# A three-stage audio block on one core: the attention loop begun after 8 of 32 sequences' statistics, with the rest of the y chunks made inside it

## The chip, the cores and the metric

The kernel runs on one core of one Trainium2 chip. The metric is the device time of one execution in microseconds, the median of several runs. TensorE (PE), VectorE (DVE), ScalarE (ACT), GpSimd (POOL) and the DMA queue of SyncE (SP) run their own instruction streams in order and meet at semaphores.

## What is computed

The input is 32 sequences of 125 steps with 24 features. Everything is float32.

```python
frames = concat(x[:, i:i + 121] for i in range(5))            # 32 x 121 x 120
h = relu(frames @ W.T + b)                                     # 32 x 121 x 128
y = gamma * (h - mean(h, (0, 1))) * rsqrt(var(h, (0, 1)) + eps) + beta
h = y + attention(layernorm(y))       # 8 heads of 16, q and k through relu, scores / sum(k), softmax, Wo, bo
h = h + ffn(layernorm(h))             # 16 experts, best 4 of each token, hidden 512, plus 2 shared experts
```

The mean and variance of the first normalisation run over all sequences and steps, so y begins only when all of h is there. The layernorm runs over the 128 features of one token, so the statistics of a sequence need that sequence alone.

## The kernel before

Work goes in sequences b (0 to 31) and, in some stages, in chunks c of four sequences (`CB = 4`, `NCH = 8` chunks).

**The front.** L530 and L838 make h in eight chunks, DVE takes statistics. Then the y stage: for each chunk ACT applies the normalisation into one of two buffers (`yt`, L850), PE turns it with four transposes (L545) into PSUM bank 2 or 3, ACT copies it out to `y_all` (L854), and DVE takes `bn_stats` of each of the four sequences (L1020). A chunk's copy comes after the next chunk's `yt` in ACT's order. After all eight chunks DVE joins the statistics of all 32 sequences in seven small instructions (`join_stats`, L1005 to L1016), ACT makes the reciprocal deviation from them with Ln and Exp (L858, L860), then copies the output bias (L863, L865), with PE's three small products for it (L550, L551, L553) around. POOL waits for both, then runs 32 times `normalise(b)` (L455, writes the layernormed rows) and `add_bias(b)` (L460); before b = 24 it runs `bias_of_shared` (L479 to L485), whose last instruction adds a bias to all expert biases in one 128x2048 operation.

**The loop.** PE, ACT and DVE each run a hand-ordered `slot(i)`. Sequence b passes through the slots: in slot b + 4 PE transposes its rows (L633), ACT copies them (`xlnt`, L928) and PE makes k, q (L683, L684) and v (L699); in slot b + 5 ACT applies relu to k and q (L910, L912) and PE makes the sums of k (L678) and the scores (L717); DVE takes the maxima (L1152) and scales them (L1160) in its slot b + 4, after it made `krec` (L1237) in slot b + 3; ACT makes eight exponentials (L880), four in its slot b + 6 and four first thing in slot b + 7; PE transposes them (L690, L735) and multiplies with v (L640, L655), and so on to the second normalisation (`join`, L1038 to L1046, every fourth slot; L1167 from DVE's slot 10 on) and the gating, which begins at slot 14.

**Behind the loop.** DVE numbers the rows of each expert in groups of four sequences (L1094 makes `ids_u`), POOL writes them to DRAM in 128 scatters (L473), PE meanwhile runs the shared experts (L608, L621), then the 136 tiles of the routed experts (L786, L795, L805) follow, and the sums.

## Time and profile before

| what | us |
|---|---|
| median of 3 runs | 644.29 (642.4 to 646.98) |
| profiled execution, its own time | 643.73 |
| its span | 641.9 |
| y stage, first `yt` to POOL's first `normalise` | 23.0 to 38.8 |
| loop, first transpose on PE to last row ids' group before the tail | 39.8 to 246 |
| scatters on POOL end, tiles begin on PE | 329 and 333.5 |

1.8 us lie outside the span. In the profile an instruction stands with its start and length in us; what stands in brackets is the idle time of its engine before it and what ended that. PE is busy for 92% of the span, ACT 63%, DVE 58%, POOL 53%. The granted clock of TensorE is 1.00 when it is 2.4 GHz and 0.50 when it is 1.2 GHz.

### The profile page before, as it was taken

To read this page: it belongs to the slowest core of one execution; us is meant where nothing else is said; L and a number is where in the kernel's file an instruction comes from. 1 tells how busy PE (TensorE), PEld (TensorE's weight loads), DVE (VectorE), ACT (ScalarE), POOL (GpSimd) and SP (SyncE) were. 2 spreads that over 40 slices of the span, in tenths; PEclk is the share of its full clock that TensorE was granted. 3 is DMA by queue.
4 is the path that set the end of the run, shared out by engine and by line. 5 is a ranking of instruction groups with operands and counts; after the bars stand their busy time and mean duration, and the time that the engine had idled before them with its cause. 6 is when DMAs were issued, how large, how long until landed. Compare 5 with 4: busy or idle time off the path is not lost.

```text
span 641.9 us, 18139 instructions
## 1 busy us (share of the span) xinstructions
PE 592.1 (92%) x4896; PEld 499.2 (78%) x4897; DVE 374.4 (58%) x1242; ACT 404.5 (63%) x1209; POOL 339.3 (53%) x404
## 2 busy tenths in 40 slices
PE   3669899999989879999999999999999999999997
PEld 1447677777777556777779999999999999999962
DVE  1535767888888734291315555565555555556496
ACT  2638989999999754434335555555555555555580
POOL 0059930033777776787734544444544444444593
PEclk9757979989999989999999999999999999999999
DMA  8993000000111111132113222222222222627444
GB/s 176 336 263 129 1 2 3 2 17 23 49 48 50 48 47 39 43 81 70 48 40 81 68 66 69 62 69 64 69 66 66 66 66 63 192 66 217 138 129 124
DMA packets 54464, 52.23 MB, mean 81 GB/s; under 512 B 11697, under 2 KB 43850, under 8 KB 54234
## 3 DMA queue, kind: packets, MB, share of 16 engines
q1 hardware_dynamic: 26338, 26.41, 15.0%
q0 software_dynamic: 10496, 16.95, 9.0%
q10 hardware_dynamic: 17559, 8.00, 5.4%
q8 instruction: 35, 0.57, 0.4%
q14 instruction: 36, 0.29, 0.2%
HBM read 32.42 MB, written 21.00 MB: 83 GB/s over the span
## 4 chain that ended last, share of the span: by engine, by line
PE 59%; ACT 18%; POOL 10%; issue 8%; DMA 3%; DVE 1%; SPq 1%; ACTq 0%; POOLq 0%; DVEq 0%
PE ps L795 20%; PE ps L805 19%; POOL ordered L473 9%; ACT w_flat L880 9%; PE ps L786 3%; PE ps L608 2%; PE ps L826 2%; PE ps L621 2%; DMA w_flat<-xT 2%; ACT w_flat L888 2%; ACT q_t L912 2%; PE ps L717 1%; ACT o_t L919 1%; PE ps L545 1%; ACT xlnt L928 1%
## 5 line engine op out<-in xcount | busy, mean ns | idle before, releaser
L962 ACT ACTIVATE hg_t<-ps,w_flat 128x128 f32<-128x128 f32 x544 | 155.6, 369 | 125.0 <-PE ps L795 125.0
L510 POOL DMA_INDIRECT results<-pad_v,xg x136 | 132.3, 973 | 149.2 <-DVE pad_v L1335 146.1
L473 POOL DMA_INDIRECT ordered<-store,slot_u x128 | 134.1, 1048 | 38.6 <-issue 34.6
L795 PE MATMUL ps<-w_flat 128*128 128x128 f32 x1088 | 149.6, 280 | 0.1
L805 PE MATMUL ps<-w_all,hg_t 128*128 x1088 | 143.9, 275 | 0.7 <-ACT hg_t L962 0.7
L1316 DVE COPY w_flat<-w_all 128x644 f32 x136 | 89.1, 655 | 82.9 <-issue 82.9
L795 PEld LDWEIGHTS ps<-w_flat 128*128 128x128 f32 x1088 | 131.8, 191 | 4.9 <-issue 0.2
L805 PEld LDWEIGHTS ps<-w_all,hg_t 128*128 128x128 f32 x1088 | 132.4, 192 | 1.0 <-issue 1.0
L880 ACT ACTIVATE w_flat<-ps,top_s,krec 121x121 f32<-121x121 f32 x256 | 96.0, 485 | 1.6 <-DVE top_s L1160 1.6
L870 ACT ACTIVATE act_t<-ps,cols_sb 128x484 f32<-128x484 f32 x64 | 40.9, 666 | 38.9 <-PE ps L608 33.9
L621 PEld LDWEIGHTS ps<-w_sb,act_t 128*121 128x121 f32 x512 | 59.1, 188 | 4.5 <-issue 2.6
L621 PE MATMUL ps<-w_sb,act_t 128*121 128x128 f32 x512 | 60.4, 279 | 1.3 <-ACT act_t L870 1.3
L1335 DVE TENSOR_TENSOR pad_v<-ps,w_flat 128x128 f32<-128x128 f32 x136 | 39.7, 292 | 35.0 <-PE ps L805 29.9
L608 PE MATMUL ps<-xt_all,w_sb 128*128 128x484 f32 x128 | 57.3, 589 | 1.8 <-ACT act_t L870 1.4
L1152 DVE TENSOR_REDUCE top_s<-ps 121x4 f32<-121x484 f32 x64 | 42.1, 658 | 6.6 <-PE ps L717 6.2
L455 POOL TENSOR_SCALAR store<-y_all,mean,rstd 121x128 f32<-121x128 f32 x32 | 25.4, 795 | 36.8 <-ACT bo_all L865 36.8
L608 PEld LDWEIGHTS ps<-xt_all,w_sb 128*128 128x128 f32 x128 | 23.3, 195 | 24.8 <-issue 17.6
L786 PE MATMUL ps<-wide_sb,xg 128*128 128x128 f32 x136 | 38.5, 283 | 2.4 <-issue 1.7
L888 ACT COPY w_flat<-ps 121x484 f32<-121x484 f32 x64 | 37.8, 590 | 4.3 <-PE ps L735 3.5
L469 POOL COPY store<-ids_u 121x4 uint32<-121x4 uint32 x32 | 6.4, 201 | 63.3 <-DVE ids_u L1094 60.0
L1328 DVE COPY w_flat<-ps 128x128 f32<-128x128 f32 x136 | 38.3, 282 | 2.1 <-PE ps L786 2.1
L717 PE MATMUL ps<-hg_t,q_t 32*121 32x121 f32 x512 | 24.6, 309 | 8.7 <-ACT w_flat L880 8.5
(176 smaller groups left out, 787.7 us busy)
## 6 DMA issues: line engine op xcount, KB each, us to landing
xg<-ordered ACTq DMA_DIRECT2D x120, 64.5 KB, 1.8
w_all<-results SPq DMA_DIRECT2D x32, 224.0 KB
w_all<-re_w SPq DMA_DIRECT2D x4, 1024.0 KB, 8.5
w_all<-re_w SPq DMA_DIRECT2D x16, 256.0 KB, 7.2
results<-pad_v,xg POOLq DMA_INDIRECT x136
ordered<-store,slot_u POOLq DMA_INDIRECT x128
y<-y_all SPq DMA_DIRECT2D x8, 224.0 KB
w_flat<-xT SPq DMA_DIRECT2D x6, 187.5 KB
```

What stands on the lines that cost most here:

```text
L473: pool.indirect_dma_start(ordered, bass.IndirectOffsetOnAxis(ap=slot_u[:, k, b:b + 1], axis=0), x2_rows[:, b, :], None).then_inc(sorted_in ...
L510: pool.indirect_dma_start(results, bass.IndirectOffsetOnAxis(ap=xg_ids[:, t % U, C:C + 1], axis=0), yg[:, t % R, :], None).then_inc(yg_out ...
L608: nc.tensor.matmul(ps[:, up_bank(c, n), 0:CW], w1_sb[:, e, fb * P:(fb + 1) * P], xt_all[:, bass.ts(c, CB), :], start=True, stop=True).then ...
L621: mm = nc.tensor.matmul(ps[0:S, bank, s * C:(s + 1) * C], act_t[:, e, fb, s * S:(s + 1) * S], w2_sb[:, e, fb, :], start=(e == 0 and fb == ...
L786: nc.tensor.transpose(ps[:, 6 + q % 2, 0:TS], xg[:, q, 0:C], ident).then_inc(xg_psum, 1)
L795: mm = nc.tensor.matmul(ps[:, 2 + q % 2, fb * TS:(fb + 1) * TS], w_t[:, q % 4, fb * P:(fb + 1) * P], xg_t[:, q % 4, :], start=True, stop=True)
L805: mm = nc.tensor.matmul(ps[:, 4 + r % 2, 0:C], hg_t[:, r % 4, fb, :], w_all[:, e, at:at + C], start=(fb == 0), stop=(fb == FB - 1))
L880: e = nc.scalar.activation(prob[:, b % 2, half, n, :], ps[0:S, h // G, h % G * S:(h % G + 1) * S], ACT.Exp, bias=top_s[:, b % 4, h:h + 1], ...
L888: nc.scalar.copy(prob_t[:, b % 2, half, :, :].rearrange("s n t -> s (n t)"), ps[0:S, PT0 + half, 0:4 * S]).then_inc(p_t_sb[half], 1)
L962: g = nc.scalar.activation(hg_t[:, q % 4, fb, :], ps[:, 2 + q % 2, fb * TS:(fb + 1) * TS], ACT.Gelu, bias=w_t[:, q % 4, F + fb:F + fb + 1])
L1152: v.tensor_reduce(top_s[:, b % 4, 4 * half:4 * half + 4].rearrange("s (j g) -> s j g", g=G), ps[0:S, 2 * half:2 * half + 2, 0:G * S].rearr ...
L1316: v.tensor_copy(w_t[:, r % 4, :], w_all[:, e, 0:WU]).then_inc(w_t_sb, 1)
```

## The change

Two constants are added: `FIRST_Y = 2` (chunks whose statistics are joined ahead of the loop) and `AHEAD_Y = 4` (chunks turned by PE ahead of the loop).

- PE turns chunks 0 to 3 ahead of the loop with the bias products among them, chunks 4 and 5 at the head of its slot 4, chunks 6 and 7 at the head of slot 5; these go to banks 4 and 5. Slot 6 begins with a wait for the last copy of y.
- ACT makes `yt` 0 to 3 and the copies of chunks 0 to 2 ahead of the loop, then the deviation of the first 8 sequences. At the head of its slot 4 stand `yt` 4, copy 3, `yt` 5, copy 4, at that of slot 5 `yt` 6, copy 5, `yt` 7, copy 6, at that of slot 6 copy 7, and at that of slot 8 Ln and Exp for the other 24 sequences.
- DVE takes the statistics of chunks 0 and 1, joins 8 sequences, takes chunk 2; chunks 3 and 4 stand in its slot 3, 5 and 6 in slot 4, chunk 7 and the join of 24 sequences in slot 5.
- POOL's `normalise(b)` waits for the first deviation where b < 8 and for the second otherwise; `add_bias(0)` alone waits for the bias.
- The two `yt` buffers move by 484 columns, off the four buffers of k.

```diff
...
     R = 8
     PRE = 7
     GS = 4
+    FIRST_Y = 2
+    AHEAD_Y = 4
     CAP = N + TS
     NULL_AT = E * CAP
     SPARE = 16
...
         left = w_flat[0:S, K * BE:(K + 1) * BE].rearrange("s (b e) -> s b e", b=B)
         ended, ended_by = (w_flat[0:1, 0:NT * E].rearrange("o (t e) -> o t e", t=NT) for n in range(2))
         h_flat = hg_t[:, :, :, :].rearrange("p n f t -> p (n f t)")
-        yt = h_flat[:, 0:2 * CW].rearrange("p (n w) -> p n w", n=2)
+        yt = h_flat[:, 4 * S:4 * S + 2 * CW].rearrange("p (n w) -> p n w", n=2)
         loose = h_flat[0:S, 2 * CW:]
         logits = loose[:, 0:BE].rearrange("s (b e) -> s b e", b=B)
         hits = loose[:, BE:BE + K * GS * E].rearrange("s (k b e) -> s k b e", k=K, b=GS)
...
             nc.gpsimd.memset(not_first[:, :, 0:1], 0.0).then_inc(pads_zero, 1)
-            pool.wait_ge(bo_sb, 2)
-            pool.wait_ge(rstd1_ok, 1)
-
             def normalise(b):
+                pool.wait_ge(rstd1_ok, 1 if b < FIRST_Y * CB else 2)
                 nc.gpsimd.tensor_scalar(x2_rows[:, b, 0:C], y_all[:, b, :], mean1[:, b:b + 1], rstd1[:, b:b + 1],
                                         ALU.subtract, ALU.mult).then_inc(x_ln, 1)
             def add_bias(b):
                 pool.wait_ge(x_ln, b + 1)
+                if b == 0:
+                    pool.wait_ge(bo_sb, 2)
                 nc.gpsimd.tensor_tensor(y_all[:, b, :], y_all[:, b, :], bo_all[:, :], ALU.add).then_inc(bias_added, 1)
             def write_ids(q, k):
...
             pe.wait_ge(params_in, 32)
-            for c in range(NCH):
+            def y_bank(c):
+                return 2 + c % 2 if c < AHEAD_Y else 4 + c % 2
+
+            def turn_y(c):
                 pe.wait_ge(yt_sb, c + 1)
                 after(pe, y_sb, c - 1)
                 for s in range(CB):
-                    mm = nc.tensor.transpose(ps[0:S, 2 + c % 2, s * C:(s + 1) * C],
+                    mm = nc.tensor.transpose(ps[0:S, y_bank(c), s * C:(s + 1) * C],
                                              yt[:, c % 2, s * S:(s + 1) * S], ident)
                 mm.then_inc(y_psum, 1)
-
+            turn_y(0)
             nc.tensor.matmul(ps[0:1, MD, 0:C], column("bv"), wo, start=True, stop=False)
             nc.tensor.matmul(ps[0:1, MD, 0:C], ones[0:1, 0:1], bo, start=False, stop=True).then_inc(bo_psum, 1)
+            turn_y(1)
             pe.wait_ge(bo_sb, 1)
             nc.tensor.matmul(ps[0:S, MD, 0:C], ones, bo_v[:, :], start=True, stop=True).then_inc(bo_psum, 1)
-            pe.wait_ge(bo_sb, 2)
-
+            for c in range(2, AHEAD_Y):
+                turn_y(c)
             def ranks(g):
                 pe.wait_ge(chosen_ok, g + 1)
...
             def slot(i):
+                if i in (4, 5):
+                    turn_y(2 * i - 4)
+                    turn_y(2 * i - 3)
+                if i == 5:
+                    pe.wait_ge(bo_sb, 2)
+                if i == 6:
+                    pe.wait_ge(y_sb, NCH)
                 if lives(i - 4):
                     b = i - 4
                     pe.wait_ge(x_ln, b + 1)
...
             act.wait_ge(bn_step, 4)
-            for c in range(NCH + 1):
+            def y_step(c):
                 if c < NCH:
                     after(act, y_psum, c - 1)
                     nc.scalar.activation(yt[:, c % 2, :], hid_t[:, c * CB:(c + 1) * CB, :].rearrange("p b s -> p (b s)"),
                                          ACT.Identity, scale=bn_t[:, 2:3], bias=bn_t[:, 3:4]).then_inc(yt_sb, 1)
                 if c > 0:
                     act.wait_ge(y_psum, c)
+                    at = 3 - c % 2 if c <= AHEAD_Y else 5 - c % 2
                     nc.scalar.copy(y_all[:, (c - 1) * CB:c * CB, :].rearrange("s b c -> s (b c)"),
-                                   ps[0:S, 3 - c % 2, 0:CB * C]).then_inc(y_sb, 1)
-
-            act.wait_ge(var1, 1)
-            nc.scalar.activation(std1[:, :], rstd1[:, :], ACT.Ln).then_inc(ln1_log, 1)
-            act.wait_ge(ln1_log, 1)
-            nc.scalar.activation(rstd1[:, :], std1[:, :], ACT.Exp, scale=-0.5).then_inc(rstd1_ok, 1)
+                                   ps[0:S, at, 0:CB * C]).then_inc(y_sb, 1)
+
+            def deviation(part):
+                of = (slice(0, FIRST_Y * CB), slice(FIRST_Y * CB, B))[part]
+                act.wait_ge(var1, part + 1)
+                nc.scalar.activation(std1[:, of], rstd1[:, of], ACT.Ln).then_inc(ln1_log, 1)
+                act.wait_ge(ln1_log, part + 1)
+                nc.scalar.activation(rstd1[:, of], std1[:, of], ACT.Exp, scale=-0.5).then_inc(rstd1_ok, 1)
+
+            y_step(0)
+            y_step(1)
             act.wait_ge(params_in, 32)
             act.wait_ge(bo_psum, 1)
             nc.scalar.copy(bo_v[:, :], ps[0:1, MD, 0:C]).then_inc(bo_sb, 1)
+            y_step(2)
             act.wait_ge(bo_psum, 2)
             nc.scalar.copy(bo_all[:, :], ps[0:S, MD, 0:C]).then_inc(bo_sb, 1)
+            y_step(3)
+            deviation(0)
             act.wait_ge(pads_zero, PADS)
             def gelu(c, n):
...
                     nc.scalar.copy(prob_t[:, b % 2, half, :, :].rearrange("s n t -> s (n t)"),
                                    ps[0:S, PT0 + half, 0:4 * S]).then_inc(p_t_sb[half], 1)
+                if i in (4, 5):
+                    y_step(2 * i - 4)
+                    y_step(2 * i - 3)
+                if i == 6:
+                    y_step(NCH)
+                if i == 8:
+                    deviation(1)
                 if lives(i - 7):
                     b = i - 7
                     exp(b, 1)
...
                 dve.wait_ge(ln_sum, done // 2 + 2)
                 v.tensor_scalar(var[:, of], var[:, of], 1.0 / C, LN_EPS, ALU.mult, ALU.add).then_inc(ready, 1)
-            for b in range(B):
-                dve.wait_ge(y_sb, b // CB + 1)
-                v.bn_stats(st_all[:, b, :], y_all[:, b, :]).then_inc(y_stats, 1)
-            dve.wait_ge(y_stats, B)
-            join_stats(mean1, rstd1, slice(0, B), 0, var1)
+            def stats_of(c):
+                dve.wait_ge(y_sb, c + 1)
+                for b in range(c * CB, (c + 1) * CB):
+                    v.bn_stats(st_all[:, b, :], y_all[:, b, :]).then_inc(y_stats, 1)
+
+            for c in range(FIRST_Y):
+                stats_of(c)
+            dve.wait_ge(y_stats, FIRST_Y * CB)
+            join_stats(mean1, rstd1, slice(0, FIRST_Y * CB), 0, var1)
+            stats_of(FIRST_Y)
             dve.wait_ge(pads_zero, PADS)
             dve.wait_ge(params_in, 32)
             v.tensor_copy(before_now[:, 0, :], region_0).then_inc(before_ok, 1)
...
                     v.tensor_tensor(top_s[:, b % 4, of], top_s[:, b % 4, of], krec[:, b % 4, of],
                                     ALU.mult).then_inc(s_top[half], 1)
+                if i in (3, 4):
+                    stats_of(2 * i - 3)
+                    stats_of(2 * i - 2)
+                if i == 5:
+                    stats_of(7)
+                    dve.wait_ge(y_stats, B)
+                    join_stats(mean1, rstd1, slice(FIRST_Y * CB, B), 4, var1)
                 if lives(i - 10):
                     b = i - 10
                     dve.wait_ge(rstd2_ok, b // CB + 1)
```

## Rows read from the trace of the kernel before

**Rows 1.** The page, part 4: the chain that ended last, by engine, by line
```profile
PE 59%; ACT 18%; POOL 10%; issue 8%; DMA 3%; DVE 1%; SPq 1%; ACTq 0%; POOLq 0%; DVEq 0%
```
**Rows 2.** Busy time in stretches: length, PE, PEld, DVE, ACT, POOL, then clock, DMA
```profile
37.50:57.40 19.90, 16.18 (x98) 12.94 (x98) 5.48 (x18) 11.68 (x35) 17.39 (x29) 0.50 0.78 225
57.40:77.90 20.50, 17.67 (x211) 13.25 (x211) 14.97 (x51) 18.74 (x57) 19.40 (x26) 1.00 0.01 2
77.90:88.10 10.20, 10.16 (x75) 7.96 (x78) 4.96 (x22) 8.31 (x26) 8.15 (x14) 0.50 0.00 1
245.00:331.00 86.00, 84.95 (x506) 63.02 (x506) 35.33 (x100) 36.68 (x57) 63.39 (x70) 1.00 0.22 54
```
**Rows 3.** Timeline of POOL and PE behind the loop: start, length, instruction
```profile
246.66 0.19 POOL L469 COPY store<-ids_u 121x4 uint32<-121x4 uint32 x1 [2.73 <-DVE ids_u L1094]
333.54 0.30 PE L786 MATMUL ps<-wide_sb,xg 128*128 128x128 f32 x1
```
**Rows 4.** Timeline of the y stage, 23 to 39 us
```profile
23.02 1.47 ACT L850 ACTIVATE hg_t<-store,bn_t 128x484 f32<-128x484 f32 x2 [0.67 <-DVE bn_t L1001]
...
26.50 2.38 PE L545 MATMUL ps<-wide_sb,hg_t 128*121 128x128 f32 x8 [0.51 <-ACT hg_t L850]
...
34.06 0.59 ACT L854 COPY y_all<-ps 121x512 f32<-121x512 f32 x1 [0.58 <-PE ps L545]
34.47 0.58 PE L551 MATMUL ps<-rows_sb 1*1 1x128 f32 x2
34.68 0.87 DVE L1020 BATCH_NORM_STATS2 st_all<-y_all 121x6 f32<-121x128 f32 x4 [0.29 <-ACT y_all L854]
36.74 0.18 DVE L1016 TENSOR_SCALAR rstd<-rstd 121x32 f32<-121x32 f32 x1
37.22 0.23 ACT L860 ACTIVATE rstd<-std 121x32 f32<-121x32 f32 x1
38.84 0.80 POOL L455 TENSOR_SCALAR store<-y_all,mean,rstd 121x128 f32<-121x128 f32 x1 [36.80 <-ACT bo_all L865]
```
**Rows 5.** Timeline of the loop's first slots, 39 to 54 us
```profile
39.77 0.43 PE L633 MATMUL ps<-wide_sb,store 121*128 121x121 f32 x1 [1.35 <-POOL store L455]
41.93 0.36 ACT L910 ACTIVATE hg_t<-ps,cols_sb 128x121 f32<-128x121 f32 x1 [1.36 <-PE ps L684]
45.85 0.19 DVE L1237 RECIPROCAL krec<-kden 121x8 f32<-121x8 f32 x1
46.79 0.66 DVE L1152 TENSOR_REDUCE top_s<-ps 121x4 f32<-121x484 f32 x1 [0.74 <-PE ps L717]
47.68 2.86 ACT L880 ACTIVATE w_flat<-ps,top_s,krec 121x121 f32<-121x121 f32 x8 [0.27 <-DVE top_s L1160]
53.68 2.87 ACT L880 ACTIVATE w_flat<-ps,top_s,krec 121x121 f32<-121x121 f32 x8
```
**Rows 6.** Timeline around `bias_of_shared`, 70 to 106 us
```profile
70.34 0.46 POOL L479 TENSOR_TENSOR act_t<-act_t 128x128 f32<-128x128 f32 x1
71.52 4.52 POOL L485 TENSOR_TENSOR w_all<-w_all,act_t 128x2048 f32<-128x2048 f32 x1
...
74.11 1.95 DVE L1160 TENSOR_TENSOR top_s<-top_s,krec 121x4 f32<-121x4 f32 x1
...
79.99 0.84 POOL L455 TENSOR_SCALAR store<-y_all,mean,rstd 121x128 f32<-121x128 f32 x1
...
80.39 0.30 DVE L1167 TENSOR_SCALAR store<-y_all,mean,rstd 121x128 f32<-121x128 f32 x1
...
89.09 0.30 PE L633 MATMUL ps<-wide_sb,store 121*128 121x121 f32 x1
94.35 0.29 PE L633 MATMUL ps<-wide_sb,store 121*128 121x121 f32 x1
99.55 0.29 PE L633 MATMUL ps<-wide_sb,store 121*128 121x121 f32 x1
105.17 0.29 PE L633 MATMUL ps<-wide_sb,store 121*128 121x121 f32 x1 [0.33 <-ACT q_t L912]
```

## The prediction

> **What bounds the kernel now.** I read the page first: its chain of work is 59% PE, 18% ACT and 10% POOL, so no one engine sets the time throughout and each stage has to be asked by itself [rows 1]. Then the busy times by stretch, where the reader is to see three things [rows 2]: from 37.5 to 57.4 us, while the loop fills, PE runs at 1.2 GHz and POOL is the busy engine, yet nobody waits for POOL after its first row; from 77.9 to 88.1 PE is at 1.2 GHz a second time; from 245 to 331 PE is busy for 84.95 of 86 us. Last the timelines of the places that the diff touches.
>
> Is a gain at the loop's start kept to the end? In the loop ACT, PE and DVE wait for each other in turn. POOL scatters a group when DVE has numbered it, and the sixth of the eight is still waited for at 246.66 [rows 3], so POOL's part moves with the loop too. The shared experts follow the loop without gaps and the tiles start at 333.54. So what the loop has won at its end comes off the whole time. Its start and its first slots are all that counts.
>
> **Step 1, the head start.** A chunk costs 0.8 on ACT, 1.2 on PE (2.38 for two, cold clock), 0.6 on ACT again and 0.9 on DVE [rows 4]. Before, the last chunk's statistics end at 35.55, the join at 36.92, the deviation at 37.45, and after the bias POOL starts at 38.84. After the change: `yt` 0 begins at 23.0 as before and PE is through with chunk 0 at 25.15. The bias pair now stands there, 1.1 (0.58 for its second half), then chunk 1: 27.4. ACT copies it until 28.0, DVE has it at 28.9, the join takes 1.3 (30.2), Ln and Exp 0.5 (30.7). The last bias product and `bo_all` fit beside this. POOL starts at 30.7: **8.1 earlier**. The bias products among the chunks cost 1.1 of a possible 9.2.
>
> **Step 2, slot 4.** ACT must do `yt` 4, copy 3, `yt` 5, PE then turns chunk 5 before it may turn row 0: 30.7 + 0.7 + 0.5 + 0.8 + 1.2 = 33.9. Before it stood at 39.77 [rows 5]. 2.2 of the 8.1 is given back: **5.9**.
>
> **Step 3, slot 5.** Row 0's `xlnt` ends at 34.8. `yt` 6, copy 5, `yt` 7 take 1.9 and the copy of 6 waits for PE, which turns 6 and 7 only after v of sequence 0, at 36.5 to 37.7. The copy leaves ACT at 38.15, and there relu of k can start, before at 41.93: **3.8**. Copy 7 stands in slot 6 ahead of the next relu of k, where ACT has the idle time that 41.93 shows in its own slot, 1.36 (the next slot has the same); its 0.6 costs nothing. If that gap were gone it would cost 0.6.
>
> **Step 4, DVE.** Chunks 3 and 4 in slot 3 (1.75) lie where DVE waited for the sums of k: nothing. Chunks 5 and 6 (1.75) follow `krec`, which ends at 46.04 - 3.8 = 42.25, so at 44.0; the maxima could have begun at 46.79 - 3.8 = 43.0. 1.0 late, and ACT's exponentials at 47.68 waited for just this [rows 5]: **2.8**. In slot 5 chunk 7 and the join, 0.9 + 1.35, make the next maxima 1.4 late; from their scaling to the exponentials at 53.68 there was 0.8 of slack, so 0.6 is seen, and the second deviation in ACT's slot 8 adds 0.5. ACT is then 1.1 late with exponentials that PE takes about 0.9 later in its order; PE itself is 0.3 late. I take **2.5** left from slot 9 on, with bounds 1.7 (all of ACT's lateness seen) and 2.8.
>
> **Step 5, POOL.** Rows 8 to 31 now wait for the second deviation, about 53.4. They are needed from slot 12, 20 us later, so no wait. But the order of POOL shifts against the loop. Before, 24 pairs take 38.84 to 70.34, 1.31 each, and the large addition runs from 71.52 to 76.04 [rows 6]. Now it is 53.4 + 16 x 1.31 = 74.4 for its first instruction and 75.6 to 80.1 for the large one: 4 us later in time, over 6 later in the loop. That matters since DVE's scaling of the maxima, at 74.11, took 1.95 and ended with POOL's addition. Such a scaling has both its operands in SBUF. The transpose of row 7 stands at 74.06 - 2.5 = 71.55 in the new kernel, that of row 8 one slot with a `join` later, 5.6 (99.55 to 105.17), at 77.2; the scaling falls beside it. It is held from 77.2 to 80.1, 2.9, against 1.8 more than its usual 0.16 before. **1.1 is lost.**
>
> At the second stall I looked for a rule. L1167, a one-source `tensor_scalar` from SBUF to SBUF, ran 0.30 at 80.39 while POOL's L455 of 79.99 was under way; no row shows it under L485 [rows 6]. The Trainium skill, SBUF — State Buffer, section Who interferes with whom, says that such an operation can enter a mode that takes the port pair shared with GpSimd, and that whoever comes first holds it for the whole instruction. By that rule L1167 of slot 10 would be held too, and the sum would keep 0.4 in place of 1.4; the row at 80.39 speaks against it for a short POOL operation.
>
> **The clock.** Before, the stall was followed by the 1.2 GHz stretch of rows 2. Two slots from 74.06 to 89.09 took 15.0 where 5.6 + 5.2 is usual, 4.2 more, of which 1.8 is the stall and **2.4 the clock**. I assume that the new stall brings the same stretch. For the rise at 57.4 I assume the same place in the work.
>
> **Sum.** 8.1 - 2.2 - 2.1 - 1.0 - 0.3 - 1.1 = 1.4 of the profiled execution's 643.73, which is 642.3. That execution is 0.56 under the median, so a median of **642.8**. The head start is 8 us; only a sixth of it should arrive.
>
> **The rivals.**
>
> *The stall is short, or brings no slow clock.* Where the large addition starts just behind the second scaling of a slot, the next scaling is 3.9 away (5.2 less 1.3) and is held 0.6 only; or PE finds enough to do and keeps 2.4 GHz. Gains of 1.2 more than before and 2.4: 643.73 - 2.5 - 1.2 to - 2.4 is 638.8 to 640.0, about 640 as a median. For it: a shift of 1 us in step 4 decides the phase. Against: my place for the addition is ahead of the first scaling. If PE's fuller first slots also bring 2.4 GHz sooner than 57.4, each slot is 0.9 shorter (PE was busy for 16.2 of 19.9 us in that stretch and gets 4.8 more).
>
> *The stall is longer: slower than before.* If the addition starts just before L1167 or the first scaling of slot 10, DVE is held for up to 4.5, 2.7 more than before, and the head start's 2.5 is gone; that is the point where it decides. If PE then idles long enough for a slow stretch up to twice the former, another 2.4: 643.8 to 646.2 for that execution, 644.4 to 646.8 as a median. For it: L1167 comes 0.5 after the addition's start in my timing. Against: the DVE instructions before (L1237 among them) passed beside L485.
>
> *The head start arrives whole.* 8.1 off: 636. It would need y's pieces to fall into idle time only. ACT idled only about 1.4 in each of the first slots and the pieces are 2.3 long, so I hold it unlikely.
>
> *The change does nothing.* Not possible for the start itself; the gain could be 0 by the stall, which is within my first case.
>
> **How the numbers follow.** Forecast case, gain 0 to 3 (641.2 to 644.2): 0.42. Short stall or no slow clock (638 to 641.2): 0.24. Long stall (644.2 to 650): 0.27. Whole head start, or more: 0.06. Beyond either: 0.01. The range runs from 639.0 to 647.0: it takes in most of both rivals of the stall, and leaves out the whole head start, some 0.07 below in all, and 0.08 above. Runs of this kernel lie 4.6 apart, so about 1%, 6.4 us, is what a measurement can tell from no change. Faster by over 1% needs 637.9 or less: the whole head start, 0.07. Slower by over 1% needs 650.7: 0.03. Within: 0.90.
>
> **What would show it.** POOL's first `normalise` near 30.7 and PE's first L633 near 33.9 (steps 1 and 2); relu of k near 38.15 (3); the first maxima near 44.0, right behind `bn_stats` and with no wait for PE (4); the row of L633 for sequence 4 at 58.75 - 2.5; POOL's L485 at 75.6 and one L1160 or L1167 some 3 long (5); the second slow stretch of the clock; the tiles' first L786 at 332. It would be wrong if y's pieces did not delay the first slots, if no DVE operation is held under L485, or if the clock rises at another slot.

## The result

| | median | runs | lowest to highest | profiled execution, its span |
|---|---|---|---|---|
| before | 643.03 us | 20 | 640.42 to 646.98 | 643.73, 641.9 |
| after | 640.32 us | 20 | 634.15 to 644.85 | 634.15, 632.2 |

The ratio is 0.9943, with an interval from 0.9924 to 0.9962: 3.7 us less (2.4 to 4.9). The ratio leaves out runs that lie over 1.5% above a kernel's fastest, here three of after's and none of before's; with all twenty on both sides the medians are 2.7 apart and the means 3.1. The forecast was 642.8, between 639 and 647, most likely within 1%.

The profiled execution of after is the fastest of its twenty, 9.6 us under that of before. So the traces show more than the typical gain, and the first thing to ask of each difference is whether it belongs to the change.

The chain of work has kept its shape (page, part 4, of after), to be held against [rows 1]:

```profile
PE 56%; ACT 20%; POOL 10%; issue 8%; DMA 3%; DVE 2%; SPq 1%; ACTq 0%; DVEq 0%; POOLq 0%
```

**The start.** Timeline of after, the places of [rows 4] and [rows 5]. `yt` 0 begins at 23.82, not at 23.02; that start differs from run to run (22.23 to 24.25 in the runs below) whatever the kernel, so 0.80 has to be taken off before two times are compared.

```profile
31.39 0.86 POOL L455 TENSOR_SCALAR store<-y_all,mean,rstd 121x128 f32<-121x128 f32 x1 [29.35 <-ACT rstd L876]
...
32.02 2.37 PE L550 MATMUL ps<-wide_sb,hg_t 128*121 128x128 f32 x8 [0.96 <-ACT hg_t L863]
...
34.19 0.41 PE L646 MATMUL ps<-wide_sb,store 121*128 121x121 f32 x1
...
36.44 1.73 PE L550 MATMUL ps<-wide_sb,hg_t 128*121 128x128 f32 x8
...
38.01 0.37 ACT L939 ACTIVATE hg_t<-ps,cols_sb 128x121 f32<-128x121 f32 x1
...
41.20 1.59 DVE L1050 BATCH_NORM_STATS2 st_all<-y_all 121x6 f32<-121x128 f32 x8
42.72 0.64 DVE L1186 TENSOR_REDUCE top_s<-ps 121x4 f32<-121x484 f32 x1
...
43.59 2.85 ACT L902 ACTIVATE w_flat<-ps,top_s,krec 121x121 f32<-121x121 f32 x8 [1.00 <-DVE top_s L1194]
...
51.95 0.79 POOL L455 TENSOR_SCALAR store<-y_all,mean,rstd 121x128 f32<-121x128 f32 x1 [9.96 <-ACT rstd L876]
...
70.61 0.29 PE L646 MATMUL ps<-wide_sb,store 121*128 121x121 f32 x1
```

The reader is to see how much of POOL's early start arrives. Less 0.80, POOL begins at 30.6 (before 38.84: 8.2 earlier), PE transposes row 0 at 33.4 (39.77: 6.4), relu of k runs at 37.2 (41.93: 4.7), the first maxima at 41.9 (46.79: 4.9), and row 7 is transposed at 69.8 (74.06: 4.25). The L550 line at 32.02 is the delay of row 0. The maxima stand right behind `bn_stats` with no wait for PE: the scores were done at 41.6, so they begin 1.1 late.

**The large addition.** Timeline of after, where [rows 6] has before:

```profile
74.16 4.52 POOL L487 TENSOR_TENSOR w_all<-w_all,act_t 128x2048 f32<-128x2048 f32 x1
75.73 3.05 DVE L1208 TENSOR_SCALAR store<-y_all,mean,rstd 121x128 f32<-121x128 f32 x1
...
78.83 0.32 PE L686 MATMUL ps<-wide_sb,store 121*128 121x121 f32 x1 [1.12 <-DVE store L1208]
...
79.58 1.48 ACT L902 ACTIVATE w_flat<-ps,top_s,krec 121x121 f32<-121x121 f32 x4 [2.30 <-DVE top_s L1194]
...
84.13 0.30 PE L646 MATMUL ps<-wide_sb,store 121*128 121x121 f32 x1
```

DVE's `normalise` at 75.73 took 3.05 and ended at 78.78, 0.1 behind POOL's addition (74.16 + 4.52 = 78.68); PE waited 1.12 for it and ACT 2.30. One slot later the same L1208 took 0.32. From row 7 to row 9 it is 84.13 - 70.61 = 13.52, in before 89.09 - 74.06 = 15.03.

**The clock.** Windows of after (columns as in [rows 2]):

```profile
24.50:37.50 13.00, 11.34 (x42) 8.69 (x43) 4.42 (x25) 9.41 (x19) 5.78 (x9) 0.50 1.13 334
37.50:41.60 4.10, 2.77 (x29) 2.14 (x28) 1.90 (x12) 3.22 (x9) 3.77 (x8) 0.92 1.15 323
41.60:54.50 12.90, 11.23 (x80) 9.09 (x80) 7.75 (x35) 9.82 (x30) 2.77 (x5) 0.50 0.99 274
54.50:78.00 23.50, 20.79 (x244) 15.33 (x240) 16.38 (x55) 21.72 (x66) 22.15 (x32) 0.99 0.01 2
78.00:88.00 10.00, 6.94 (x76) 5.69 (x77) 7.26 (x26) 8.42 (x26) 9.41 (x16) 1.00 0.01 3
```

At 1.2 GHz the core ran until 37.8 and again from 41.6 to about 55. The stretch behind the hold, 77.9 to 88.1 in [rows 2], is not there: 1.00. POOL's numbering of the sixth group and the tiles' first transpose, the rows of [rows 3]:

```profile
237.81 0.19 POOL L471 COPY store<-ids_u 121x4 uint32<-121x4 uint32 x1
...
324.67 0.30 PE L799 MATMUL ps<-wide_sb,xg 128*128 128x128 f32 x1
```

They come 8.85 and 8.87 earlier. So the pair of traces adds up like this: row 7 is 3.45 earlier (4.25 less the 0.80 of the later start); rows 7 to 9 are 1.5 shorter, since the hold is 1.1 longer but no 1.2 GHz stretch follows; a 1.2 GHz stretch that before has at 129.1 to 132.5 and after has not is worth 1.4; more of these in the shared part at 230 to 245 (granted clock 0.77 before, 1.00 after) are likely most of the 2.5 that remain to 8.85; the last 0.8 comes in the tail. Of these terms the first and the hold are the change's; this sum is worked out from one execution of each kernel, and its clock terms are estimates. Over the twenty runs of after the time follows the mean granted clock (0.978 in the run of 634.15, 0.960 in that of 644.80; correlation -0.94, 5.4 us for 0.01 of clock).

### The profile page after: what moved, and what is told of

Its sections match the earlier page's. It is cut to its first block, busy times and chain, and to the rows that moved or that the text cites. A ratio compares the mean times of both kernels' runs of the same rounds, so it can differ in the third digit from the quotient of the medians.

```text
span 632.2 us, 18147 instructions
## 1 busy us (share of the span) xinstructions
PE 582.3 (92%) x4896; PEld 491.4 (78%) x4897; DVE 375.0 (59%) x1249; ACT 403.3 (64%) x1211; POOL 339.6 (54%) x404
## 4 chain that ended last, share of the span: by engine, by line
PE 56%; ACT 20%; POOL 10%; issue 8%; DMA 3%; DVE 2%; SPq 1%; ACTq 0%; DVEq 0%; POOLq 0%
PE ps L808 21%; PE ps L818 19%; ACT w_flat L902 9%; POOL ordered L475 9%; PE ps L799 3%; PE ps L614 2%; PE ps L839 2%; DMA w_flat<-xT 2%; ACT q_t L941 2%; ACT w_flat L910 2%; ACT o_t L948 1%; PE ps L627 1%; ACT hg_t L939 1%; ACT xt_all L964 1%; ACT xlnt L957 1%
## 5 line engine op out<-in xcount | busy, mean ns | idle before, releaser
L892 ACT ACTIVATE act_t<-ps,cols_sb 128x484 f32<-128x484 f32 x64 | 40.8, 665 | 38.9 <-PE ps L614 33.9
L627 PEld LDWEIGHTS ps<-w_sb,act_t 128*121 128x121 f32 x512 | 57.6, 184 | 4.6 <-issue 2.6
L627 PE MATMUL ps<-w_sb,act_t 128*121 128x128 f32 x512 | 59.0, 275 | 1.3 <-ACT act_t L892 1.3
L614 PE MATMUL ps<-xt_all,w_sb 128*128 128x484 f32 x128 | 55.9, 577 | 1.8 <-ACT act_t L892 1.4
L471 POOL COPY store<-ids_u 121x4 uint32<-121x4 uint32 x32 | 8.1, 252 | 51.6 <-DVE ids_u L1128 48.1
```

The source lines that it names most:

```text
L614: nc.tensor.matmul(ps[:, up_bank(c, n), 0:CW], w1_sb[:, e, fb * P:(fb + 1) * P], xt_all[:, bass.ts(c, CB), :], start=True, stop=True).then ...
L627: mm = nc.tensor.matmul(ps[0:S, bank, s * C:(s + 1) * C], act_t[:, e, fb, s * S:(s + 1) * S], w2_sb[:, e, fb, :], start=(e == 0 and fb == ...
```

## The experiments

The theory to be tested: the change wins a fixed amount at the start of the loop, and the length of a DVE operation held under POOL's large addition, with the clock behind it, takes part of it back. The rivals: nobody is held and the gain is the clock's; or the gain is that of one part of the change alone (early statistics, y in the slots, the bias products). The experiments e1 to e4 ran on one chip (29 runs of before, median 642.31), e5 to e8 on a second (14 runs, 640.22), e9 to e12 on a third (23 runs, 640.18). Times of a row "behind `yt` 0" are the difference of the two rows in the trace. Kernels run on different chips are compared by their ratios to before; a difference of 1 us between two kernels can't be told from these runs.

### e1: before, the large addition in eight pieces

```diff
-                nc.gpsimd.tensor_tensor(re_b2_all, re_b2_all, <se_b2, 16 experts>, ALU.add).then_inc(bias_ok, 1)
+            def bias_piece(n):
+                some = w_all[:, 2 * n:2 * n + 2, F + FB:WU]
+                nc.gpsimd.tensor_tensor(some, some, <se_b2, 2 experts>, ALU.add).then_inc(bias_ok, 1)
...
+                if b >= 3 * B // 4:
+                    bias_piece(b - 3 * B // 4)
                 normalise(b)
...
-            dve.wait_ge(bias_ok, 1)
+            dve.wait_ge(bias_ok, 8)
```

> The kernel before, with POOL's one large addition to the expert biases (128x2048, 4.52 us) cut into eight of 128x256, one ahead of each of POOL's last eight normalise. Theory A (the hold of a DVE operation under the large addition is paid in full, and the slow clock stretch behind it follows from it): 1.8 us of hold and up to 2.4 of clock go, so 1.8 to 4.2 us less than before, no DVE operation over 0.8 us between 70 and 90 us, no 1.2 GHz stretch there. Rival B (the slow stretch comes by itself and the hold is hidden behind PE): within 1 us of before. Rival C (eight pieces hold DVE eight times): each piece at most 0.6, 1 to 2 us slower.

639.25 (12 runs), ratio 0.9952 [0.9925, 0.9980]: 3.1 us less (1.3 to 4.8). Timeline of e1, POOL's piece, the DVE scaling beside the second of them, and the transposes of rows 7 and 8:

```profile
71.61 0.72 POOL L487 TENSOR_TENSOR w_all<-w_all,act_t 128x256 f32<-128x256 f32 x1
...
73.19 0.29 PE L637 MATMUL ps<-wide_sb,store 121*128 121x121 f32 x1
73.23 0.45 DVE L1164 TENSOR_TENSOR top_s<-top_s,krec 121x4 f32<-121x4 f32 x1
...
73.62 0.73 POOL L487 TENSOR_TENSOR w_all<-w_all,act_t 128x256 f32<-128x256 f32 x1
...
79.04 0.27 PE L637 MATMUL ps<-wide_sb,store 121*128 121x121 f32 x1
```

The scaling that took 1.95 in [rows 6] takes 0.45, rows 7 to 8 are 5.85 apart, and no 1.2 GHz stretch stands between 70 and 90. The eight pieces together take 5.8 of POOL where one instruction took 4.52; nobody waits for that. A hold exists, and it is the long addition that makes it. By the medians it costs before some 3 us with what follows it; in the traces rows 7 to 9 take 15.03 in before and 11.31 here (row 9 at 84.50), 3.7 less.

### e2: after, the same cut

```diff
+                if b >= 3 * B // 4:
+                    bias_piece(b - 3 * B // 4)
                 normalise(b)
```

> The changed kernel with the same cut of POOL's large addition into eight. In the changed kernel a one-source DVE operation (L1208) was held 3.05 us, 2.75 over its length. Theory A: 2.6 us less than the changed kernel, and more than the same edit gives to the hold alone in the kernel before (1.8); about 6.3 us less than before in all. Rival B (hold hidden): within 1 us of the changed kernel, 3.7 under before.

634.89 (6 runs), ratio 0.9879 [0.9835, 0.9922]: 7.8 us less than before, where 6.3 was expected. Against e1 on the same chip this is 639.25 - 634.89 = **4.4 us: what the change is worth where no long hold disturbs it**. The spread of the two sets of runs (12 and 6) leaves about 2.4 to 6.3. In the profile row 7 stands 46.9 behind `yt` 0, in e1 50.2: 3.3 earlier. The longest DVE operation there beside a piece is as long as the piece:

```profile
85.04 0.73 POOL L489 TENSOR_TENSOR w_all<-w_all,act_t 128x256 f32<-128x256 f32 x1
85.12 0.73 DVE L1212 TENSOR_SCALAR store<-y_all,mean,rstd 121x128 f32<-121x128 f32 x1
```

This run kept 1.2 GHz from the y stage until 50, without the rise of after at 37.8. So its rows up to row 3 can be held against those of before, which has 1.2 GHz there too. Row 3 in before and in e2 (`yt` 0 at 23.02 and at 23.72):

```profile
52.82 0.41 PE L633 MATMUL ps<-wide_sb,store 121*128 121x121 f32 x1
49.47 0.41 PE L650 MATMUL ps<-wide_sb,store 121*128 121x121 f32 x1
```

Row 3 is 29.80 behind `yt` 0 in before, e1 and e11, and 25.75 here: the head start is worth 4.05 at row 3 with the same clock, without the short rise. From row 3 to row 4 e2 takes 6.03 and e1 5.27, although the clock rises sooner behind row 3 in e2 (0.6, in e1 1.4): this is where the lead falls from 4.05 to 3.3.

### e3: after, DVE takes the maxima ahead of chunks 5, 6 and 7

```diff
-                if i in (3, 4):
-                    stats_of(2 * i - 3)
-                    stats_of(2 * i - 2)
-                if i == 5:
-                    stats_of(7)
-                    ...join of 24 sequences
+                if i == 3:
+                    stats_of(3)
+                    stats_of(4)
...
+                if i == 4:
+                    stats_of(5)
+                    stats_of(6)
+                if i == 5:
+                    stats_of(7)
+                    ...join of 24 sequences
                 gating(i)
```

> The changed kernel with DVE's y statistics of slots 4 and 5 moved from the head of the slot to behind the maxima and kden, where DVE waited 2.3 us for v. Theory A (step 4 of the prediction: they delay the maxima by 1.0 and 1.4, of which 1.0 and 0.6 are seen by ACT): the first maxima follow PE's scores within 0.8 us, and 0.6 to 1.6 us less than the changed kernel, 4.3 to 5.3 under before. Rival D (PE at 1.2 GHz is the bound of slots 6 to 8, so an earlier exponential is not used): within 0.5 us of the changed kernel.

644.65 (12 runs), ratio 1.0039 [1.0005, 1.0074]: slower than before, a miss. The first maxima did come earlier (40.39, 18.2 behind `yt` 0; in after, which had the same early rise of the clock, 18.9). But the join now ends too late for ACT, which has the second deviation in its slot 8. Timeline of e3:

```profile
50.53 0.18 DVE L1045 TENSOR_SCALAR rstd<-rstd 121x24 f32<-121x24 f32 x1
50.74 0.22 ACT L874 ACTIVATE std<-rstd 121x24 f32<-121x24 f32 x1 [1.97 <-DVE rstd L1045]
...
52.73 1.18 PE L730 MATMUL ps<-hg_t,q_t 32*121 32x121 f32 x16 [1.61 <-ACT w_flat L902]
...
53.97 0.66 DVE L1186 TENSOR_REDUCE top_s<-ps 121x4 f32<-121x484 f32 x1 [2.17 <-PE ps L730]
```

ACT waits 1.97 for DVE, PE 1.61 for ACT, DVE 2.17 for PE: a wait that goes round. Rows 3 to 4 took 8.49, and 4 to 5, at 1.2 GHz, 7.58; after has 6.59 and 5.22. Then the hold, 3.93 in this run, made rows 7 to 8 10.32. Where two thirds of ACT's slot stand behind an instruction that nobody needs for 20 us, its producer must not be moved back without it.

### e4: after, all of y ahead of the loop, early statistics kept

```diff
-    AHEAD_Y = 4
+    AHEAD_Y = 8
...
-                if i in (4, 5):
-                    turn_y(2 * i - 4)
-                    turn_y(2 * i - 3)
...
             deviation(0)
+            for c in range(4, NCH + 1):
+                y_step(c)
```

> The changed kernel with one part undone: all eight y chunks are turned and copied ahead of the loop, while the deviation of the first eight sequences still comes after the fourth yt and DVE's statistics stay where the change put them. Row 0 is turned about 36.5 instead of 34.2, relu of k of sequence 0 about 38.6 instead of 38.0. Theory A (the early statistics are the gain; y inside the slots only moves work that ACT and PE have to do in order either way): within 1 us of the changed kernel, about 3 under before. Rival E (y inside the loop fills idle time of the first slots): 2 or more slower than the changed kernel, 1 to 2 under before.

642.78 (12 runs), ratio 0.9996 [0.9970, 1.0022]: no gain. The statistics of 8 sequences alone move POOL's start as in after (31.00, 7.6 behind `yt` 0), but PE comes to row 0 only at 36.37 (12.9 behind; after 10.4), since it turns chunks 4 to 7 first. Up to row 3 this run too had 1.2 GHz throughout, as before and e2. Its row 3 (`yt` 0 at 23.44):

```profile
50.27 0.41 PE L643 MATMUL ps<-wide_sb,store 121*128 121x121 f32 x1
```

That is 26.83 behind `yt` 0, where before has 29.80 and e2 25.75. Of the 4.05 at row 3, 2.97 is the early statistics and 1.08 y in the slots. In the runs' times neither part shows: by the expectations the median should have been 1 to 3 under before. The hold was here too, 3.05 (L1202 at 77.31), and rows 8 to 9 took 8.70 with a short 1.2 GHz stretch. Yet in this trace row 9 is still 2.9 ahead of that of before (63.18 and 66.07 behind `yt` 0), so the hold doesn't explain why the median has no gain. That stays open; the interval leaves room for 1.9.

### e5 and e6: after, the addition at another place in POOL's order

```diff
-                if b == 3 * B // 4:
+                if b == 19:
```

> The changed kernel with POOL's bias work (bias_of_shared, with the uncut 4.52 us addition) ahead of row 19 in place of row 24. Theory F (a DVE operation with both its ports' worth of SBUF operands is held from its own start to the end of POOL's addition, so the loss is the addition's end less the next such operation's start): the addition runs about 67.6 to 72.1, between the second scaling of one slot (66.9) and the first of the next (70.7); that one is held 1.45, against 3.05 - 0.3 in the changed kernel. About 1.3 us less than the changed kernel, 5 under before. Rival G (the loss is the addition's own length whatever its place): same as the changed kernel.

The hold moves to a scaling of the maxima, and is short, as worked out from the phase (1.61, expected 1.45). Timeline of e5:

```profile
67.99 4.55 POOL L487 TENSOR_TENSOR w_all<-w_all,act_t 128x2048 f32<-128x2048 f32 x1
...
70.95 1.61 DVE L1194 TENSOR_TENSOR top_s<-top_s,krec 121x4 f32<-121x4 f32 x1
```

636.82 (9 runs), ratio 0.9933 [0.9911, 0.9955]: 4.3 us less. Rows 7 to 8 took 7.30, with 3.4 us at 1.2 GHz behind the hold. Its interval overlaps both measurements of after (0.9943, 0.9978), so that it is faster than after isn't shown.

```diff
-                if b == 3 * B // 4:
+                if b == 18:
```

> The same, ahead of row 18. Theory F: the addition runs about 66.3 to 70.8, it begins just before the second scaling at 66.9, which is held 3.9: 1.1 us more than the changed kernel, 2.5 more than with row 19. Rival G: the same as with row 19. After both the slow clock may follow, after this one rather.

Timeline of e6:

```profile
65.27 4.51 POOL L487 TENSOR_TENSOR w_all<-w_all,act_t 128x2048 f32<-128x2048 f32 x1
...
65.59 4.21 DVE L1194 TENSOR_TENSOR top_s<-top_s,krec 121x4 f32<-121x4 f32 x1
```

The hold has the length that was expected, and in this execution it cost what such a hold should: rows 6 to 7 took 10.27, and with 639.54 it is the slowest of its six. But the median is 634.58, ratio 0.9911 [0.9882, 0.9939], not slower than e5. The profile agrees with the theory, and the median doesn't: it was to be 2.5 above e5 and is 2.2 below.

### e10: at row 18 once more

```diff
-                if b == 3 * B // 4:
+                if b == 18:
```

> The kernel with the bias work ahead of row 18 once more, for another profile. In the first, the second scaling of the slot began 0.32 after POOL's addition and was held 4.2, and the execution was 639.5 where its other runs were 632.6 to 637.6. Theory J (who comes first differs from run to run: where the scaling is through before POOL's addition begins, the next one, 3.8 later, is held about 0.4): either again 4.2 held and near 639, or at most 0.7 held and 633 to 636. Rival K (always held 4.2, the runs differ by something else): 4.2 held and a time of 633 to 636.

One execution: L487 at 65.67, the scaling held again, rows 6 to 7 9.78, and 636.94 all the same, between the 639 of the one theory and the 633 to 636 of its rival; 1.2 GHz for 3.4 us behind it where e6 had 10. The long hold recurs, and what follows it differs. Why six runs with the addition at 18 have so low a median stays open: that in some of them the addition misses the scaling was not seen in either trace.

```profile
66.15 4.05 DVE L1194 TENSOR_TENSOR top_s<-top_s,krec 121x4 f32<-121x4 f32 x1
```

### e7: after, the addition cut, chunks 5 and 6 behind the maxima

```diff
-                if i in (3, 4):
+                if i == 3:
...
+                if i == 4:
+                    stats_of(5)
+                    stats_of(6)
                 gating(i)
```

> The changed kernel with the addition cut in eight (as in e2) and only the statistics of chunks 5 and 6 moved behind the maxima in DVE's slot 4; chunk 7, the join and the deviation stay as the change has them. Theory A with what the run of both moves showed (the join behind the maxima came too late for the deviation that ACT makes ahead of four exponentials in slot 8, and ACT and PE stood for 1.97 and 1.61): this move alone brings the first maxima 0.9 forward, 0.7 to 1.0 us less than e2. Rival D (PE at 1.2 GHz bounds these slots): within 0.4 us of e2.

631.83 (6 runs), ratio 0.9885 [0.9853, 0.9917]. Chunk 7 and the join stay in their place, so ACT waits for nothing. Timeline of e7: the maxima first, the eight statistics behind them.

```profile
41.56 0.66 DVE L1190 TENSOR_REDUCE top_s<-ps 121x4 f32<-121x484 f32 x1 [0.55 <-PE ps L734]
42.34 0.66 DVE L1190 TENSOR_REDUCE top_s<-ps 121x4 f32<-121x484 f32 x1
43.18 1.64 DVE L1054 BATCH_NORM_STATS2 st_all<-y_all 121x6 f32<-121x128 f32 x8
```

The maxima stand 18.0 behind `yt` 0. In after, where the clock had risen in the same way and relu of k stands at the same 14.2, it is 18.9: the 0.9 that was expected. Row 7 stands at 45.2 (e2 46.9); some of this is an earlier rise of the clock, at about 47.5. In time e7 can't be told from e2: the intervals are nearly the same, and the 0.7 to 1.0 expected is too little for them to show.

### e8: after, the addition cut, the order of e3, the second deviation one slot later

```diff
-                if i == 8:
+                if i == 9:
                     deviation(1)
```

> The changed kernel with the addition cut in eight, all of DVE's late pieces behind the maxima (chunks 5, 6 in slot 4, chunk 7 and the join in slot 5) and the second deviation moved from ACT's slot 8 to its slot 9, where the join is 5 us old. Theory A: no wait of ACT for the join, the transpose of row 4 some 1.5 earlier than in e2; 1.0 to 2.0 us less than e2, 8 to 9 under before. Rival H (the late join was not what made the run of both moves slow): as slow as that run, at or over before less the 3 us of the cut.

632.97 (6 runs), ratio 0.9882 [0.9855, 0.9909], where 1 to 2 less than e2 was expected: in time not to be told from e2. Rows 3 to 4 took 6.50 where e3 had 8.49, and row 7 stands 45.4 behind `yt` 0, that of e2 46.9. Most of this difference, 0.9, was there already at POOL's first row (6.65 and 7.57 behind `yt` 0): the clock fell to 1.2 GHz 2.1 behind `yt` 0 here, and ahead of `yt` 0 in e2. The second deviation comes at 54.78, 4.4 us behind the join, and waits for nothing. So the miss of e3 was ACT's place for the deviation, and not the order on DVE.

### e9: before, the bias products among the first chunks

```diff
                 mm.then_inc(y_psum, 1)
+                if c == 0:
+                    ...bias pair
+                if c == 1:
+                    ...last bias product
```

> The kernel before with one part of the change alone: the bias products and copies stand among the first three y chunks in place of behind the join, as in the changed kernel; all 32 sequences' statistics are still joined ahead of the loop. Theory A: POOL waits for the deviation alone and starts 1.3 us earlier behind it, while the y stage gets 1.1 longer by the bias pair where PE and ACT alternate: 0.2 to 0.8 less than before. Rival I (the bias pair fits into PE's or ACT's gaps of the y stage): 1.3 less.

641.27 (12 runs), ratio 1.0001 [0.9976, 1.0027]: nothing that can be seen, where 0.2 to 0.8 was expected; so small a gain or loss would not show. Timeline of e9 beside [rows 4]:

```profile
35.35 0.59 ACT L854 COPY y_all<-ps 121x512 f32<-121x512 f32 x1 [0.58 <-PE ps L545]
...
38.26 0.23 ACT L865 ACTIVATE std<-rstd 121x32 f32<-121x32 f32 x1 [2.32 <-DVE rstd L1018]
...
38.94 0.80 POOL L455 TENSOR_SCALAR store<-y_all,mean,rstd 121x128 f32<-121x128 f32 x1 [36.90 <-ACT rstd L867]
```

The products push the last copy of y from 34.06 to 35.35, the 1.3 that they no longer take behind it. POOL starts at 38.94 in place of 38.84. By the trace that part of the change is worth nothing by itself.

### e11 and e12: before and after once more

No edit; each kernel as it is.

> The kernel before once more, for a second profile. If the hold of its scaling (1.95 at 74.1) and the 1.2 GHz stretch of 10 us behind it are a fixed cost, both are there again; if the stretch comes and goes, the hold is within 0.3 of the first and the stretch is shorter, missing or elsewhere. First transposes at the same distance from the first yt within 0.3 us.

Timeline of e11, one execution of 642.81:

```profile
71.99 4.52 POOL L485 TENSOR_TENSOR w_all<-w_all,act_t 128x2048 f32<-128x2048 f32 x1
...
73.63 2.91 DVE L1160 TENSOR_TENSOR top_s<-top_s,krec 121x4 f32<-121x4 f32 x1
```

Here the clock rose at 53, 4 us sooner than in the first trace of before. The loop runs ahead of POOL by 0.8 more (row 7 is 50.2 behind `yt` 0, not 51.0), and the hold is 2.91 in place of 1.95, more than the 0.3 that the expectation allowed. The 1.2 GHz stretch, from 77.1 to 87.4 here, was there again.

> The changed kernel once more, for a second profile and beside the kernel with the bias alone on one chip. Steps from the first yt on within 0.3 us of the first profile as far as the clock is the same: row 0 at 10.4, relu of k at 14.2, row 7 at 46.8 behind the first yt. A one-source operation held about 3 us. Time 3 to 4 under before.

639.41 (10 runs), ratio 0.9978 [0.9953, 1.0004], 1.4 us less than before where the first measure gave 3.7; the intervals of the two just touch. Timeline of e12 (an execution of 642.23), and its windows behind the hold:

```profile
73.72 4.51 POOL L487 TENSOR_TENSOR w_all<-w_all,act_t 128x2048 f32<-128x2048 f32 x1
73.96 4.36 DVE L1208 TENSOR_SCALAR store<-y_all,mean,rstd 121x128 f32<-121x128 f32 x1
```

```profile
78.00:86.00 8.00, 6.36 (x43) 5.55 (x43) 5.16 (x17) 5.21 (x15) 7.50 (x13) 0.57 0.02 4
86.00:90.00 4.00, 3.81 (x50) 2.92 (x49) 2.14 (x10) 4.00 (x14) 2.59 (x5) 1.00 0.00 0
```

Three expectations missed. The rows of the start came 0.5 sooner than expected (POOL's first row 7.07 behind `yt` 0 and not 7.57, row 0 at 9.86, relu of k at 13.7), with the clock falling to 1.2 GHz 1.5 behind `yt` 0 and not 0.4; row 7 stands at 46.4, in the first trace of after at 46.8. The hold was to be about 3, and the time 3 to 4 under before. The operation meets the addition 0.24 behind its start in place of 1.57, is held 4.36, and 1.2 GHz follows: rows 8 to 9 take 10.78 where an undisturbed slot of [rows 6] has 5.20. In the first trace rows 8 to 9 took 84.13 - 76.34 = 7.79. That is 3.0 between two executions of one kernel, 1.3 of it the longer hold.

How much of a lead is kept to the end can be read from pairs of traces: how much earlier the second kernel of a pair is, counted behind `yt` 0.

| pair | row 3 | row 7 | row 9 | row 31 | first tile |
|---|---|---|---|---|---|
| e1, e2 (no long hold) | 4.05 | 3.3 | 4.0 | 4.1 | 4.9 |
| before, after | 4.9 | 4.25 | 5.8 | 7.5 | 9.7 |
| e11, e12 | 4.55 | 3.8 | 3.5 | 2.3 | -0.2 |

From e1 to e2 the lead stays. From e11 to e12 all of it is gone at the first tile, although at row 9, with the hold past in both, 3.5 of it was there. What differs there is the clock. Windows of e11 and of e12:

```profile
160.00:240.00 80.00, 70.08 (x708) 52.99 (x709) 57.82 (x263) 69.50 (x203) 63.46 (x75) 0.96 0.18 49
160.00:240.00 80.00, 70.89 (x678) 53.70 (x679) 54.62 (x249) 66.56 (x191) 61.53 (x72) 0.91 0.18 47
```

e12 has four stretches of 1.2 GHz between 160 and 242, with no large addition near them, and e11 has 1.2 GHz only behind 228. Whether the change makes such stretches more or less frequent isn't shown.

## Why the prediction was right, and where its terms were off

**Steps 1 and 2, the head start: right.** POOL's first row was forecast for 30.7 and came at 30.6 (0.80 taken off). Row 0's transpose came at 33.4, 0.5 sooner than the 33.9 of step 2: chunks 4 and 5 were turned in one run of 2.37 from 31.2 on, while the prediction had put ACT's pieces end to end ahead of it.

**Steps 2 to 4, the first slots: the mechanism right, the losses of steps 2 and 3 put too large.** Relu of k came at 37.2 and not at 38.15. Half of that is row 0; the rest is the turn of chunks 6 and 7, which began at 35.6 and not at 36.5, 2.25 behind row 0's transpose and not 2.6 (in e2, at 1.2 GHz, at the same place, so that it isn't the clock). For step 4 e2 is the trace to read, since its clock was low as in before. At relu of k its lead is 4.7, at the first maxima 4.05: they came at 42.75 by the same count, right behind `bn_stats`, which delayed them by 0.7 where 1.0 was forecast. From row 3 to row 4 another 0.75 went, where 0.3 was forecast for slot 5 and the second deviation. So step 4 came to 1.4 in place of 1.3, and the lead at row 7 is 3.3 (e1 to e2) in place of 2.5: nearly the whole 0.8 is steps 2 and 3. In after the maxima stood at 41.9, since the clock was up from 37.8 to 41.6 and the scores were done 1.2 sooner than in e2; `bn_stats` delayed them all the same, by 1.1.

Row 7 behind `yt` 0 is 51.0, 50.2, 50.2 and 51.3 in the four traces with the old start (before, e1, e11, e9) and 46.8, 46.9, 46.7 and 46.4 in those of after, e2, e5 and e12: 4.0 on the average, with the clock's differences in it. The bounds of 1.7 and 2.8 were too low: they let only the loss of step 4 and behind it vary, and took the two terms of steps 2 and 3 as sure, where pieces on three engines had been put end to end.

The prediction also assumed the clock's first rise at the same place of the work. It came at about 55 in after and at 57.4 in before; from e11, where it came at 53, one can read what that is worth: 0.8 of before's 51.0. Two executions of one kernel differ as much (57.4 and 53 in before and e11, 55 and 48.4 in after and e12).

**Step 5, the hold: right that there is one, wrong in the operation.** The addition was forecast for 75.6 to 80.1 and ran 73.4 to 77.9 by the same count, since POOL got the second deviation at 51.15 and not at 53.4. The prediction let the scaling beside row 8's transpose be held for 2.9, and took L1167, the one-source `tensor_scalar`, as free, since one of 0.30 had run beside a short POOL operation at 80.39 [rows 6]. It was just this operation, L1208 in after, that was held, for 3.05, and again in e12 and e4. The rule that the prediction weighed and set aside (the Trainium skill, SBUF — State Buffer, section Who interferes with whom: such an operation can take the shared port pair, and whoever came first holds it for the instruction) is the one that the trace bears out. The row at 80.39 was no evidence for the large addition, and not for its length alone: POOL's operation there was a `tensor_scalar`, the addition is a `tensor_tensor`, and pieces of the addition as short as that `tensor_scalar` do hold (0.73 in e2). By luck the loss is the 1.1 forecast: 3.05 - 1.95. In e12 and e11 it is 4.36 - 2.91 = 1.45.

**The clock behind the hold: wrong as an assumption.** The forecast had the same stretch on both sides. The profiled execution of after had none, which is part of why it lies 8 under the forecast's 642.3. In e12 one followed, of 7 us, and one of about 10 in each of the three traces with the old start and the whole addition (before, e9, e11). The prediction also said that what the loop has won at its end comes off the whole time. That left out the low stretches elsewhere, which the trace of before has too, at 129.1 to 132.5 and in 230 to 245: with them the lead at the first tile was 9.7 in one pair of traces and -0.2 in another. The two sums side by side:

| | forecast | measured |
|---|---|---|
| start, at row 7 | 2.5 | 3.3, 3.8 and 4.25 (pairs of traces); e1 to e2 in time 4.4 |
| hold, after less before | -1.1 | -1.1 and -1.45 (traces) |
| sum | 1.4 | 3.7 [2.4, 4.9] and 1.4 [-0.3, 3.0] |

The start less the hold, some 2 to 3, lies between the two measurements. So the forecast's 1.4 was low by its first term, as far as the traces show, and the clock's term, which was put at nothing, can add or take more than that. The range held the median. The long stall, a rival with 0.27, is what e12's trace shows at its full length of 4.36; that rival had it slower than before, and e12 is not, since the start gives more than 2.5 and before's own hold can be 2.91. The rival of the short stall had the median, 640.3, nearest to its number (about 640), but not by its mechanism: the hold was not short.

Two small slips in the prediction's sums change nothing: the long stall's 643.8 to 646.2 comes to 643.9 to 646.3 by its own terms, and the 0.03 for over 650.7 is more than the 0.01 left beyond 650.

**What stays open.** What decides whether a 1.2 GHz stretch follows a hold, and how long. It isn't the length of the hold alone: 10 us behind 1.95 (before), none behind 3.05 (after), 3.4 behind the same 3.05 (e4), 7 behind 4.36 (e12), 3.4 behind 4.05 (e10), 10 behind 4.21 (e6). Why the addition at row 18 has no higher median than at row 19, and why e4 has no gain. Whether the gain differs between chips or the two measurements merely scatter.

And how much of the gain in time comes by way of the clock. The mean granted clock is 0.968 over after's twenty runs; over the runs of before on the three later chips it is 0.963, 0.966 and 0.964. On the third of them, where after was measured again, after has 0.004 more than before. At 5.4 us for 0.01 that goes with some 2 us, as much as the gain there. A first low stretch that ends some us sooner, as in after, raises the mean by itself, so this doesn't make the clock a separate cause; but no run holds the clock fixed, and the rival isn't ruled out for the time. What is shown apart from the clock is the lead at row 3, 4.05.

The best kernel of the study is after with the addition cut (e2, e7, e8): 1.2% under before, where the change alone gives 0.2 to 0.6%, and the cut alone 0.5%.

## What to carry to other kernels

Work that is moved into the filling of a pipeline pays by as much as the in-order engines are idle there; read that idle time from the trace, piece by piece, and don't add the pieces up end to end. A single long POOL instruction on SBUF can stop DVE until it ends, and how long depends on where the loop happens to stand, so whatever moves the loop by a microsecond changes that loss; cut it into pieces that are no longer than the loop's own operations (in e1 that alone gave before 3.1 us, where the change gave 1.4 to 3.7). And before an operation is put back in one engine's order, look for the engine that has its consumer ahead of something urgent.

## What the runs showed of the hardware

**A held operation ends with the operation that holds it.** In ten of ten traces with the whole addition the end of the held operation is that of POOL's addition to within 0.1 us (75.73 to 78.78 against 78.68; 73.96 to 78.32 against 78.23; 73.63 to 76.54 against 76.51; 65.59 to 69.80 against 69.78). Seen held: `tensor_tensor` with both operands in SBUF (even 121x4, 0.16 us by itself) and `tensor_scalar` from SBUF to SBUF. Seen to pass beside the addition, from 0.1 us into it on (65.38 in e6): copies, `tensor_tensor` and reductions with an operand in PSUM, and the reciprocal of `kden` (0.19). Both agree with the Trainium skill (SBUF — State Buffer, Who interferes with whom), which names the second SBUF input and the two-port mode as what needs the shared ports. The pieces of 0.72 hold too: the one-source operation took 0.73 in e2, and in e8 0.85, where it began 0.04 ahead of the piece. The rows of e8:

```profile
77.60 0.85 DVE L1208 TENSOR_SCALAR store<-y_all,mean,rstd 121x128 f32<-121x128 f32 x1
77.64 0.72 POOL L489 TENSOR_TENSOR w_all<-w_all,act_t 128x256 f32<-128x256 f32 x1
```

**Which POOL operation it is matters.** In eight traces (before, e1, e9, e11, after, e2, e4, e12), from 40 to 100 us, the one-source operation ran nine times beside a POOL `tensor_scalar` with up to 0.79 left to run, and took 0.29 to 0.39. The scaling, 0.16 by itself, took up to 0.46 beside the ordinary additions of the bias (0.45 long; it ended with them) and at most 0.32 beside POOL's `tensor_scalar`, though up to 0.66 of that was left.

**The clock's low stretches come and go between executions of one kernel,** and the time with them: after's twenty runs lie between 634.15 and 644.85, with mean granted clocks from 0.978 down to 0.958. One profiled execution isn't enough to size a change of 0.5%: the pair of traces gives 9.6 us, the medians 2.7, those on another chip 0.8.

**A busy PE stood at 1.2 GHz and a less busy one at 2.4.** In after PE was busy for 11.34 of 13.00 us from 24.5 to 37.5 and stayed at 1.2 GHz, and from 78 to 88 it kept 2.4 GHz when busy for 6.94 of 10.00.
